# AdaLN block on eight cores: pair sums from raw x by moments, second norm from sums of squares, modulation in nine groups, four weight units in the first pass

## The chip, the cores and the metric

The kernel runs as one program on all 8 cores of a Trainium2 chip, with no exchange between them. Each core has an engine for matmuls (TensorE, PE in the profile), three elementwise engines (VectorE = DVE, ScalarE = ACT, GpSimd = POOL), a sync engine (SP) that issues all the transfers here, and 16 DMA engines. The metric is device time in microseconds of the slowest core, the median of several runs.

## The reference

x is [2, 2048, 1024], two batch rows of 2048 tokens with 1024 features. A conditioning vector gives six vectors of 1024 per batch row: shift, scale and gate for each of two branches.

```python
mod = (silu(c) @ wmod).reshape(2, 6, 1, -1)
sa, ca, ga, sb, cb, gb = mod[:, 0], ..., mod[:, 5]
ga = (2*(ga >= 0) - 1) * maximum(abs(ga), 0.25)      # gb likewise
h = layernorm(x) * (1 + ca) + sa
x = x + ga * attn(h)
h = layernorm(x) * (1 + cb) + sb
x = x + gb * ffn(h)
# attn: per feature l, q = h[:, :, l] is 2 x 2048;
#   softmax(q q^T / sqrt(2048)) is 2 x 2, mixes the two batch rows; result h + mix
# ffn: silu(h Wg^T) * (h Wu^T), then Wd^T; 2752 hidden features
```

So the attention needs, for each feature, the sums over all 2048 tokens of h, of its square, and of the product of the two batch rows. The layer norms run over the 1024 features of a token.

## The kernel before

**Tiling.** A core owns 256 tokens of each batch row, 512 columns in all (T). For the sums over tokens it reads all of x: 16 pairs of tiles, a pair being 128 tokens of both batch rows, 1 MB. The order of pairs is rotated so that its own tokens are pairs 4 and 5. Everything after the sums works on its own 512 tokens, features on partitions, in 8 blocks k of 128 features (KD).

**The pairs** (loop over NPAIR = 16). The ring xt has 8 tiles. VectorE takes statistics of a pair (L473, L476); ScalarE the root (L346); VectorE the reciprocal, the shift (L489) and the normalisation of batch row 0 in place (L494); ScalarE that of row 1 (L353). ScalarE and GpSimd square the normalised tiles (L361, L302), GpSimd multiplies the two rows (L307, cross). TensorE sums over tokens with a stationary matrix that has one column of ones (to_row0, to_row1; L741, L749), accumulating in PSUM banks 0 and 1. The own pairs are also transposed on TensorE, raw and normalised (turn_own, L724), four pieces each, which ScalarE copies out (keep_own, L339) into x_f and xhat_f. SP loads pair i + 8 when pair i's sums and product are done, and for the own pairs when their normalised turn is done (L243 to L248).

**The modulation.** wmod comes in 12 parts of 2 MB, 512 columns each. modulate(j) (L762) is TensorE work per part; a group of parts is then copied to SBUF (keep_rows, L390), turned to features on partitions (turn_rows, L773) and taken by VectorE (take, L524). Before, there are four groups, of 4, 2, 4 and 2 parts: sa with ca, ga, sb with cb, gb. Parts 0 to 3 stand behind sums 5, 9, 13 and 15. The last group, gb, is multiplied on VectorE during the tiles of the feed-forward (gb_products).

**The middle.** The sums are copied and turned (L512, L383, L814), VectorE runs a chain of small operations over 16 columns to the 2 x 2 softmax and to three coefficients, which are multiplied by the gate (L516 to L587). VectorE and ScalarE build the residual in x_f (L596, L401), with additions on GpSimd and VectorE (L314, L602). The token means for the second norm come from sums over features on TensorE (L787), as soon as the addends are known; the mean is spread over partitions (L781), subtracted (L609), squared (L408), summed, rooted, inverted (L622), spread again. xd is then scaled and shifted to x_raw.

**The feed-forward.** Each fp32 operand is split in a high and a low part (x_hi, x_lo, w_hi, w_lo), and a product is three matmuls: hi x hi, hi x lo, lo x hi. Weights come as 43 units of 512 KB, two per tile of 128 hidden features, in a ring of 5; ScalarE casts the high part (L414), VectorE subtracts the low one (L614), for unit 1 GpSimd (L318). Tile 0 is run by blocks k as x_hi and x_lo appear, two units per block (L864 to L876, the first pass). Tiles 1 to 21 are dense (L889 to L893). Then the down projection in 16 units (L917 to L920), and the output.

Each engine's instructions are in the order in which they stand in its function, and wait on semaphores.

## Time and profile before

| | us |
|---|---|
| median of 3 runs | 500.41 |
| lowest, highest run | 499.12, 525.46 |
| span of the profiled execution, slowest core | 495.2 |
| spans of the 8 cores | 491.3 to 495.2 |

The page gives the profiled execution's own time by its span alone: first to last instruction of core 7. What lies around the span is 3.9 us to the fastest run and 5.2 us to the median. Busy shares of the span: TensorE 91% (448.2 us), VectorE 50%, ScalarE 36%, GpSimd 13%. Read the profile in three stretches: up to about 90 us the pairs, up to about 130 us the middle, and from there the feed-forward.

### The profile page before, as it was taken

To read this page: it belongs to the slowest core of one execution; us is meant where nothing else is said; L and a number is where in the kernel's file an instruction comes from. 1 tells how busy PE (TensorE), PEld (TensorE's weight loads), DVE (VectorE), ACT (ScalarE), POOL (GpSimd) and SP (SyncE) were. 2 spreads that over 40 slices of the span, in tenths; PEclk is the share of its full clock that TensorE was granted. 3 is DMA by queue.
4 is the path that set the end of the run, shared out by engine and by line. 5 is a ranking of instruction groups with operands and counts; after the bars stand their busy time and mean duration, and the time that the engine had idled before them with its cause. 6 is when DMAs were issued, how large, how long until landed. Compare 5 with 4: busy or idle time off the path is not lost.

```text
span 495.2 us, 5897 instructions; the slowest of 8 cores (491.3 to 495.2 us)
## 1 busy us (share of the span) xinstructions
PE 448.2 (91%) x2424; PEld 330.0 (67%) x2424; DVE 248.0 (50%) x395; ACT 179.7 (36%) x228; POOL 66.7 (13%) x45
## 2 busy tenths in 40 slices
PE   0389588978689999999999999999999999999997
PEld 0134122443468888888888878888888777788775
DVE  2899999497973456614356643343425332322100
ACT  2598777364572322214333222232424121221100
POOL 1357677142320000000000000000000000000000
PEclk9999987997899999999999999999999999999999
DMA  7999999999522222273322224323006334234000
GB/s 219 342 334 338 338 334 345 332 336 337 196 82 90 85 87 85 85 255 120 135 85 86 85 85 145 143 92 130 35 1 234 102 115 135 73 129 138 21 23 21
DMA packets 14140, 78.59 MB, mean 159 GB/s; under 512 B 1824, under 2 KB 1952, under 8 KB 10528
## 3 DMA queue, kind: packets, MB, share of 16 engines
q1 hardware_dynamic: 14112, 78.21, 46.7%
q8 instruction: 19, 0.31, 0.2%
q14 instruction: 9, 0.07, 0.0%
HBM read 76.10 MB, written 2.10 MB: 158 GB/s over the span
## 4 chain that ended last, share of the span: by engine, by line
PE 75%; DVE 8%; ACT 1%; issue 1%; DVEq 0%; ACTq 0%
PE ps L891 15%; PE ps L893 15%; PE ps L892 15%; PE ps L920 8%; PE ps L917 8%; PE ps L919 8%; DVE x_f L596 2%; PE ps L741 1%; PE ps L762 1%; DVE x_raw L638 1%; DVE xd L624 1%; PE ps L773 1%; DVE xd L609 1%; DVE w_lo L614 1%; DVE bn L473 1%
## 5 line engine op out<-in xcount | busy, mean ns | idle before, releaser
L891 PE MATMUL ps<-x_hi,w_hi 128*128 128x512 f32 x328 | 127.9, 390 | 0.8 <-DVE w_lo L614 0.8
L893 PE MATMUL ps<-x_hi,w_lo 128*128 128x512 f32 x328 | 127.6, 389 | 0.0
L892 PE MATMUL ps<-x_lo,w_hi 128*128 128x512 f32 x328 | 127.6, 389 | 0.0
L614 DVE TENSOR_TENSOR w_lo<-w_raw,w_hi 128x1024 fp32r<-128x1024 f32 x42 | 51.4, 1230 | 68.6 <-ACT w_hi L414 68.0
L891 PEld LDWEIGHTS ps<-x_hi,w_hi 128*128 128x128 f32 x328 | 61.6, 188 | 14.7 <-DVE w_lo L614 1.2
L892 PEld LDWEIGHTS ps<-x_lo,w_hi 128*128 128x128 f32 x328 | 61.6, 188 | 12.8
L893 PEld LDWEIGHTS ps<-x_hi,w_lo 128*128 128x128 f32 x328 | 61.6, 188 | 12.7
L920 PE MATMUL ps<-h_hi,d_lo 128*128 128x512 f32 (+1 forms) x176 | 69.3, 394 | 0.0
L917 PE MATMUL ps<-h_hi,d_hi 128*128 128x512 f32 x176 | 69.2, 393 | 0.0
L414 ACT CAST w_hi<-w_raw 128x1024 fp32r<-128x1024 f32 x43 | 45.1, 1054 | 64.0 <-DMA w_raw<-wgu 63.6
L741 PE MATMUL ps<-xt,unit 128*32 128x512 f32 x128 | 37.7, 723 | 32.4 <-ACT sq L361 32.0
L919 PE MATMUL ps<-h_lo,d_hi 128*128 128x512 f32 x168 | 65.4, 389 | 0.0
L649 DVE TENSOR_TENSOR d_lo<-d_raw,d_hi 128x1408 fp32r<-128x1408 f32 x16 | 26.0, 1626 | 61.8 <-ACT d_hi L436 61.7
L441 ACT ACTIVATE h_raw<-ps 128x512 f32<-128x512 f32 (+1 forms) x22 | 13.2, 600 | 92.9 <-PE ps L893 92.9
L436 ACT CAST d_hi<-d_raw 128x1408 fp32r<-128x1408 f32 x16 | 22.0, 1377 | 67.7 <-DMA d_raw<-wdn 67.7
L473 DVE BATCH_NORM_STATS2 bn<-xt 128x6 f32<-128x512 f32 x64 | 39.6, 682 | 11.8 <-DMA xt<-x 10.5
L741 PEld LDWEIGHTS ps<-xt,unit 128*32 128x32 f32 x128 | 8.1, 123 | 54.2 <-issue 54.2
L676 DVE TENSOR_TENSOR h_raw<-ps,h_raw 128x512 f32<-128x512 f32 (+1 forms) x22 | 15.2, 692 | 57.4 <-ACT h_raw L441 57.4
L307 POOL TENSOR_TENSOR cross<-xt 128x1024 f32<-128x1024 f32 x16 | 38.9, 2433 | 33.2 <-ACT xt L353 24.8
L920 PEld LDWEIGHTS ps<-h_hi,d_lo 128*128 128x128 f32 (+1 forms) x176 | 33.0, 187 | 9.4 <-issue 2.8
L917 PEld LDWEIGHTS ps<-h_hi,d_hi 128*128 128x128 f32 x176 | 33.0, 188 | 8.3 <-issue 1.7
L741 PE MATMUL ps<-sq,unit 128*32 128x512 f32 x128 | 37.7, 725 | 0.0
(124 smaller groups left out, 414.5 us busy)
## 6 DMA issues: line engine op xcount, KB each, us to landing
wm<-wmod SPq DMA_DIRECT2D x12, 2048.0 KB, 18.7
w_raw<-wgu SPq DMA_DIRECT2D x42, 512.0 KB, 4.2
xt<-x SPq DMA_DIRECT2D x16, 1024.0 KB, 15.1
d_raw<-wdn SPq DMA_DIRECT2D x16, 704.0 KB, 4.8
out<-x_f SPq DMA_DIRECT2D x8, 256.0 KB, 4.3
w_raw<-wgn SPq DMA_DIRECT2D x1, 512.0 KB, 4.4
eye_t<-eye SPq DMA_DIRECT2D x1, 64.0 KB, 8.1
ct<-cT SPq DMA_DIRECT2D x1, 8.0 KB, 8.4
```

Source lines behind the costliest of these rows:

```text
L307: g.tensor_tensor(cross[i % CROSS_RING][:], xt[i % XRING][:, 0, :], xt[i % XRING][:, 1, :], ALU.mult).then_inc(cross_done, 1)
L414: s.copy(w_hi[m % W_RING][:], w_raw[m % W_RING][:]).then_inc(whi_done, 1)
L473: v.bn_stats(bn[i % 2][:, n, h, :], xt[i % XRING][:, n, h * HALF:(h + 1) * HALF]).then_inc(bn_done, 1)
L614: v.tensor_tensor(w_lo[m % W_RING][:], w_raw[m % W_RING][:], w_hi[m % W_RING][:].bitcast(F32), ALU.subtract).then_inc(w_done, 1)
L649: v.tensor_tensor(d_lo[u % D_RING][:], d_raw[u % D_RING][:], d_hi[u % D_RING][:].bitcast(F32), ALU.subtract).then_inc(d_done, 1)
L741: ins = mm(ps[q * QP:(q + 1) * QP, SUMS[h], :], to_row0, of[:, h * HALF:(h + 1) * HALF], start=i == 0, stop=i == NPAIR - 1 and (q + h) % 2 ...
L891: mm(bank, hi[:, w], x_hi[:, k, :], start=k == 0, stop=False)
L892: mm(bank, hi[:, w], x_lo[:, k, :], start=False, stop=False)
L893: ins = mm(bank, lo[:, w], x_hi[:, k, :], start=False, stop=k == KD - 1)
L917: mm(bank, hi[:, w], h_hi[:, t, :], start=t == 0, stop=False)
L919: mm(bank, hi[:, w], h_lo[:, t, :], start=False, stop=False)
L920: ins = mm(bank, lo[0:n, w], h_hi[0:n, t, :], start=False, stop=t == NTILE - 1)
```

## The change

- **Pairs.** Nothing is normalised for the sums. The tiles of raw x, their squares and their products are multiplied by stationary matrices of four columns (pick, NCOEF = 4): for each token 1/std, -2 mean/var, -mean/(std std') and their like, so that the rows of PSUM hold the moments of the normalised tokens. Terms that don't depend on the feature are added up apart (constant, constants) and spread by one matmul with ones. VectorE makes the coefficients per batch of two pairs (BATCHES; the last two have one pair), after the statistics of the pair that follows, in operations on one column. Squares have a ring of four; GpSimd squares row 1 of pairs 4, 5, 7, 8, 9, 10. Only the own pairs are normalised, by ScalarE, for xhat_f. A pair's raw turn now stands directly ahead of its sums, the normalised one ahead of the sums four pairs later.
- **Modulation.** Nine groups: sa with ca by halves of the features, ga by halves, sb with cb by quarters, gb. The attention is computed per half. Its result (att) is built without the gate; the gate multiplies it into x_f at last (residual). wmod's columns are reordered on the host to match. Part 0 is loaded after pair 11. A fifth buffer lies at the end of the ring's memory.
- **Second norm.** Sum of x and sum of squares over features, variance as their difference, limited at 0 from below; 1/std and the shift are spread, one after the other.
- **First pass.** Four units (EARLY = 4, tiles 0 and 1) per block k, in PSUM banks 0 to 3. The last three parts of sb and cb are multiplied and turned inside it. Unit 5 has a buffer of its own (SPARE). GpSimd subtracts units 1 and 2, VectorE 0 and 3 and all of x_lo.
- gb's products move from tiles 2 and 9 to 4 and 11, its rows, copy, turn and take by two tiles.

```diff
-PART_COUNTS = (4, 2, 4, 2)
+PART_COUNTS = (2, 2, 1, 1, 1, 1, 1, 1, 2)
+BATCHES = ((0, 2), (2, 4), (4, 6), (6, 8), (8, 10), (10, 12), (12, 14), (14, 15), (15, 16))
+SLOT_OF_PART = (0, 1, 2, 3, 0, 1, 2, 4, 2, 4, 2, 2)
...
+            def coefs(b):
+                dve.wait_ge(std_done, b + 1)
+                dve.wait_ge(eps_added, b + 1)
+                first, end = BATCHES[b]
+                v.reciprocal(pick[:, first:end, 0:4, 0], ...).then_inc(inverted, 1)
+                dve.wait_ge(inverted, b + 1)
+                for i in range(first, end):
+                    v.tensor_scalar(pick[:, i, 4, 3:4], pick[:, i, 0, 0:1], pick[:, i, 1, 0:1], None, ALU.mult).then_inc(product_done, 1)
+                    for n in range(NB):
+                        ins = v.tensor_scalar(pick[:, i, n, 1:2], mv[:, i, n, 0:1], pick[:, i, 2 + n, 0:1], -2.0, ALU.mult, ALU.mult)
...
             for i in range(NPAIR):
+                squares(i)
+                if i + 1 == BATCHES[BATCH_OF[i]][1]:
+                    root(BATCH_OF[i])
+                if is_own(i):
+                    keep_own(x_f, (i - FIRST_OWN) * PIECES)
+                if is_own(i - 3):
+                    normalise(i - 3)
+                if is_own(i - 5):
+                    keep_own(xhat_f, (OWN + i - 5 - FIRST_OWN) * PIECES)
...
             for i in range(NPAIR):
+                if is_own(i):
+                    pe.wait_ge(x_loaded[i % XRING], 16 * (i // XRING + 1))
+                    turn_own((i - FIRST_OWN) * PIECES)
+                if is_own(i - 4):
+                    pe.wait_ge(xhat_own, i - 4 - FIRST_OWN + 1)
+                    turn_own((OWN + i - 4 - FIRST_OWN) * PIECES)
                 sums(i)
...
+            v.tensor_scalar(var_f[:], var_f[:], 0.0, EPS, ALU.max, ALU.add).then_inc(var_done, 1)
...
+            pe.wait_ge(whi_done, EARLY)
             for k in range(KD + 1):
                 if k < KD:
                     pe.wait_ge(xhi_done, k + 1)
-                    for m in units_of(0):
+                    for m in range(EARLY):
                         mm(ps[:, m, :], w_hi[m][:, k * P:(k + 1) * P], x_hi[:, k, :], start=k == 0, stop=False)
+                q = k // KQ + 1
+                if q < NQ:
+                    if k % KQ == 0:
+                        modulate(FIRST_PART[G_B + q])
+                    else:
+                        turn_rows(G_B + q)
```

## Rows read from the trace of the kernel before

**Rows 1.** The page: span, granted TensorE clock in 40 slices, GB/s in 40 slices.
```profile
span 495.2 us, 5897 instructions; the slowest of 8 cores (491.3 to 495.2 us)
...
PEclk9999987997899999999999999999999999999999
...
GB/s 219 342 334 338 338 334 345 332 336 337 196 82 90 85 87 85 85 255 120 135 85 86 85 85 145 143 92 130 35 1 234 102 115 135 73 129 138 21 23 21
```

**Rows 2.** Chain of waits, 79 to 95 us; columns: start us, us, engine, line.
```profile
79.00 3.64 PE ps L741 x16
...
85.34 3.43 PE ps L741 x32
...
88.78 0.86 PE ps L749 x8
...
89.63 1.72 PE ps L762 x16
...
91.35 1.88 PE ps L814 x16
...
95.44 0.08 DVE tmp L548
```

**Rows 3.** Timeline, 14 to 26 us; start us, us, engine, line, tiles, idle before.
```profile
14.11 2.47 DVE L473 BATCH_NORM_STATS2 bn<-xt 128x6 f32<-128x512 f32 x4 [3.58 <-DMA xt<-x]
...
16.50 0.33 DVE L476 BATCH_NORM_AGGREGATE mv<-bn 128x2 f32<-128x12 f32 x2
...
23.94 2.12 PEld L724 LDWEIGHTS ps<-eye_t,xt 128*128 128x128 f32 x16 [1.66 <-DMA xt<-x]
```

**Rows 4.** Timeline, 80 to 85 us, VectorE and GpSimd.
```profile
80.17 1.90 POOL L302 TENSOR_TENSOR sq<-xt 128x1024 f32<-128x1024 f32 x1 [0.82 <-DVE xt L494]
...
80.20 1.88 DVE L489 SCALAR_TENSOR_TENSOR shift<-mv,rstd 128x1 f32<-128x1 f32 x1
...
82.00 2.95 DVE L494 TENSOR_SCALAR xt<-xt,mv,rstd 128x1024 f32<-128x1024 f32 x1
...
82.02 2.38 POOL L307 TENSOR_TENSOR cross<-xt 128x1024 f32<-128x1024 f32 x1
```

**Rows 5.** Groups by line and form: busy us, mean ns | idle before.
```profile
L361 ACT ACTIVATE sq<-xt 128x1024 f32<-128x1024 f32 x26 | 26.3, 1051 | 0.2
```

**Rows 6.** Timeline, 94 to 110 us.
```profile
94.23 0.26 DVE L524 COPY mod<-ps 128x16 f32<-128x16 f32 x2 [0.76 <-PE ps L773]
...
99.76 0.17 DVE L583 TENSOR_TENSOR coef_pad<-tmp,tmp 128x16 f32<-128x16 f32 x1
...
101.21 1.92 PE L762 MATMUL ps<-wm,silu_pad 128*32 128x512 f32 x16 [0.20 <-DMA wm<-wmod]
...
101.76 8.02 ACT L401 ACTIVATE scaled<-xhat_f,coef_pad 128x256 f32<-128x256 f32 x16 [2.65 <-DVE coef_pad L587]
```

**Rows 7.** Chain of waits, one multiply-add and one dense matmul.
```profile
109.48 0.35 DVE x_f L596
...
155.84 0.23 PE ps L891
```

**Rows 8.** Timeline, 120 to 147 us.
```profile
122.81 0.95 DVE L622 RECIPROCAL rstd_f<-std_f 128x128 f32<-128x128 f32 x1 [2.36 <-ACT std_f L417]
...
124.74 1.16 PE L781 MATMUL ps<-rstd_f,rows_of 128*128 128x128 f32 x8
...
126.50 2.34 POOL L318 TENSOR_TENSOR w_lo<-w_raw,w_hi 128x1024 fp32r<-128x1024 f32 x1 [11.87 <-ACT w_hi L414]
...
127.02 1.84 DVE L631 TENSOR_SCALAR cb<-mod 128x16 f32<-128x16 f32 x1
...
130.30 0.98 PE L864 MATMUL ps<-x_hi,w_hi 128*128 128x512 f32 x2 [3.61 <-ACT x_hi L430]
...
145.34 0.50 PE L891 MATMUL ps<-x_hi,w_hi 128*128 128x512 f32 x1 [0.79 <-DVE w_lo L614]
```

**Rows 9.** DMA issues on the page: count, KB each, median us to landing.
```profile
w_raw<-wgu SPq DMA_DIRECT2D x42, 512.0 KB, 4.2
```

More of the change, by code:

```diff
@@ L120, in small @@
         return t
[L122 removed]
+    mod_rows.append(small("mod_rows8", [HALF]))
     unit = small("unit", [QP + 1])
@@ L131, in build @@
     bn = [small(f"bn{r}", [NB, NHALF, 6]) for r in range(2)]
-    mv = [small(f"mv{r}", [NB, 2]) for r in range(2)]
-    std = [small(f"std{r}", [NB]) for r in range(2)]
-    rstd = [small(f"rstd{r}", [NB]) for r in range(2)]
-    shift = [small(f"shift{r}", [1]) for r in range(2)]
+    mv = small("mv", [NPAIR, NB, 2])
+    spreads = small("spreads", [NPAIR, 2, NB])
+    shift_own = small("shift_own", [OWN, NB])
+    constant = small("constant", [NSTAT, NPAIR])
+    constants = small("constants", [NSTAT])
+    constants_all = small("constants_all", [NSTAT])
     rows_of = small("rows_of", [NQUARTER, P])
@@ L212, in load_part @@
             def load_part(j):
-                before = [i for i in range(j) if slot_of(i) == slot_of(j)]
+                before = [i for i in range(j) if SLOT_OF_PART[i] == SLOT_OF_PART[j]]
                 if before:
@@ new lines, in _, with square_of @@
+            s.activation(eps_root[:], eps_t[:], ACT.Sqrt)
+            keep_rows(2)
+            for k in range(KH, KD):
+                scaled(k)
+            def w_hi_cast(m):
+                act.wait_ge(w_loaded[w_slot(m)], 16 * w_loads(m))
+                s.copy(w_hi[w_slot(m)][:], w_raw[w_slot(m)][:]).then_inc(whi_done, 1)
+            def square_of(k):
+                act.wait_ge(x2_done, k + 1)
+                s.activation(xsq[:, k, :], x_f[:, k, :], ACT.Square).then_inc(xsq_done, 1)
@@ new lines, in _ @@
+            for k in range(KH):
+                if k == 2:
+                    keep_rows(3)
+                square_of(k)
+            w_hi_cast(0)
+            w_hi_cast(1)
+            for k in range(KH, KD):
+                square_of(k)
+            act.wait_ge(x_summed, 1)
+            s.activation(square_f[:], ps[:, X_SUM, 0:P], ACT.Square, scale=1.0 / D).then_inc(mean_squared, 1)
+            w_hi_cast(2)
+            act.wait_ge(var_done, 1)
+            s.activation(std_f[:], var_f[:], ACT.Sqrt).then_inc(std2_done, 1)
@@ L430, in _ @@
                 s.copy(x_hi[:, k, :], x_raw[:, k, :]).then_inc(xhi_done, 1)
-            for m in range(2, W_RING):
+            for m in range(EARLY, SPARE + 1):
                 w_hi_cast(m)
@@ new lines, in take_halves, with take_quarter @@
+            def take_halves(group, first, h):
+                cols = columns_of(group, PART_COUNTS[group], NCOL, "p (c i n) -> p i n c")
+                for i in range(PART_COUNTS[group]):
+                    ins = v.tensor_copy(mod[:, first + i, :, half_of(h)], cols[:, i])
+                ins.then_inc(taken, 1)
+                dve.wait_ge(taken, group + 1)
+            def take_quarter(q):
+                cols = columns_of(G_B + q, 2, KQ, "p (i c n) -> p i n c")
+                for i in range(2):
+                    ins = v.tensor_copy(mod[:, 3 + i, :, q * KQ:(q + 1) * KQ], cols[:, i])
+                ins.then_inc(taken, 1)
+                dve.wait_ge(taken, G_B + q + 1)
+                v.tensor_scalar(cb1[:, :, q * KQ:(q + 1) * KQ], mod[:, 4, :, q * KQ:(q + 1) * KQ], 1.0, None, ALU.add).then_inc(mod_b_done, 1)
@@ new lines, in residual @@
+            def residual(h):
+                for k in range(h * KH, (h + 1) * KH):
+                    for n in range(NB):
+                        ins = v.scalar_tensor_tensor(x_f[:, k, batch(n)], att[:, k, batch(n)], gate[:, 0, n, k:k + 1],
+                                                     x_f[:, k, batch(n)], ALU.mult, ALU.add)
+                    ins.then_inc(x2_done, 1)
+            dve.wait_ge(own_kept, OWN_PIECES)
+            attention(0)
+            attention(1)
+            dve.wait_ge(att_done, KD)
```

706 lines of the change are left out of this document (362 added, 344 removed).

## The prediction

> **What bounds the kernel now.** I read the page first, then the chain of waits, then the timeline of the first 160 us by engine. The page gives a span of 495.2 us, TensorE at full clock in nearly every slice behind the eleventh, and DMA at about 335 GB/s up to the tenth [rows 1]: a first part that loads and normalises, and a second that is matmuls alone. From 145.34 us on they run without a gap worth naming, so the end is fixed by when the dense matmuls begin and how many are left. I therefore follow three moments. T0, all sums over the pairs done: 88.78 + 0.86 = 89.6 us [rows 2]. S, first matmul of the first pass: 130.30 [rows 8]. And the start of tile 2: tile 1 starts at 145.34 [rows 8] and has 48 matmuls, and in its pass each adds 0.227 to the chain, shown as 0.23 [rows 7] (10.9), so 156.3. So T0 to S is 40.7 and S to tile 2 is 26.0. What comes behind tile 2 (the same 936 matmuls, the down projection, one transfer of 2 MB a few tiles later) I leave equal: there every weight is ready before its tile in both kernels.
>
> The span lies 3.9 us under the fastest run and 5.2 under the median of 500.4. The sum is a difference of spans, put on the median.
>
> **Stage one, to T0.** Removed from VectorE: the 1024-wide normalisation, 0.80 when free and 2.95 when not, and the two-tensor shift, 1.88 at worst [rows 4]. From 14.11 to the end of the aggregates at 16.83 is 2.72 of statistics [rows 3]; with the new wait behind them I take 2.8. Added per batch of two: an add of eps (0.17), a reciprocal (0.2 with its wait) and ten one-column multiplies at 0.08 start to start, the pitch of independent small ones [rows 2]: 1.1 us. VectorE alone needs 14.1 + 15 x 2.8 + 8 x 1.2 = 66 us.
>
> But the ring of tiles is slower. Loads of x land every 3.1 us (1.05 MB at 335 GB/s) [rows 1], pair 4 at 23.9 [rows 3], so VectorE has the coefficients of pairs 2 and 3 at 28.4. TensorE sums two pairs in 3.43 + 0.86 = 4.3 warm [rows 2], to 32.7, and turns pair 4 (2.1 [rows 3]) to 34.7. ScalarE stands in the copies of those pieces (35.2), and the squares (1.05 each [rows 5]) and the root of the next batch are queued behind them: root at 36.6, coefficients 37.7. The same round again (sum, turn pair 5, copy, three squares, root) gives 46.4 for pairs 6 and 7. TensorE sums them to 50.7; the normalised pair 4 is turned and copied only behind ScalarE's two normalisations, to 54.0, and pair 5 to 58.0. Pairs 12 and 13 are loaded behind just that. A transfer of 0.5 MB lands 4.2 after issue [rows 9], one of 1 MB so 5.8: pair 12 at 59.8, pair 13 at 63.8, pair 15 at 70.0. The coefficients of pairs 12 and 13 follow the statistics of 14 (66.9 + 2.8 + 1.1 = 70.9). Then TensorE has 4.3 for these two pairs, 1.72 for a part of the modulation, 3.4 + 0.9 for the last two: **T0 = 81.3, 8.3 earlier**. A cold clock in these 10 us, as behind the gap before 79.00 where 16 records took 3.64 and not 1.7 [rows 2], costs up to 3 (upper end).
>
> The add of eps covers four columns in SBUF. A shift that met a GpSimd square waited its 1.88 out [rows 4]; GpSimd now has 16 products and 6 squares, some 49 us, nearly back to back from 28 on. I expect about 1 us per batch there, but VectorE has that slack while it waits for the root: nothing in the sum, 2 at the upper end.
>
> **Stage two, T0 to S.** Part 1 of the modulation 1.72, the turn of sums and rows from 91.35 until the take at 94.23, with gaps: 4.8 (now 4.6) [rows 2, 6]. Chain of small VectorE work from mod to coefficients: 94.23 to 99.93 is 5.7, with a copy of rows inside that goes to ScalarE, so about 5.2 [rows 6]; half as many columns don't shorten it, as each takes its fixed 0.17. It is now run twice. ScalarE's scaling is 1.0 us per k (8.02 / 8) [rows 6], VectorE one multiply-add pair (0.35 each [rows 7]) behind: 5.1 per half. Two halves: 20.6. Gate and residual, again two halves: take 0.4, four linked ops 0.8, eight multiply-adds 2.9: 8.2. Last square and its sum 1.1. Variance, root, reciprocal (0.95) 2.1, then two spreads of 1.16 in a row and gaps 2.6 [rows 8]. Then on TensorE part 6 (1.72), kept 0.7, turned 1.0, taken 0.6, x_raw and x_hi 1.4: 5.5. Sum 44.9. GpSimd now subtracts w_lo 1 and 2 right behind VectorE's w_lo 0. That is where the two-operation step on var_f comes, from SBUF to SBUF; its nearest row is cb1 at 127.02, which took 1.84 and not 0.17 against such a subtraction of 2.34 [rows 8]. Add 2.0 (bounds 0 and 2.3). The Trainium skill, "SBUF — State Buffer", section "Who interferes with whom", says such operations and GpSimd's exclude each other for whole instructions; the rows agree. **46.9, 6.2 longer**: what is gone (the x_f sums, the mean, its subtraction, xd's squares) was partly hidden, and halves double a chain of fixed costs.
>
> Data isn't late: part 6 had landed by 101.2 behind six parts and all of x [rows 6], and TensorE asks for the new part 6 near 121. S = 81.3 + 46.9 = 128.2.
>
> **Stage three, S to tile 2.** 96 matmuls at 0.227: 21.8. In between three parts (5.2) and three turns (2.7) on TensorE, before hidden in front of S. Each turn is followed by only 1.8 of matmuls, while take, cb1, x_raw and x_hi need 2.1: 0.3 three times. Tile 2 uses tile 0's banks, so it waits for silu and product, 0.7 past the last matmul. **31.3, 5.3 longer**; before, the first pass crawled at VectorE's pace but did one tile less. Halved clock at its start: 0 to 2. VectorE has some 6.1 per quarter and TensorE 8.1, so TensorE sets the pace. Parts 8 and 9 are issued only behind the parts before them in their buffers; at about 9 us for an idle 2 MB transfer (4.2 + 1.5 MB at 335 GB/s [rows 1, 9]) they come 2 to 4 us before their turn.
>
> Sum: -8.3 + 6.2 + 5.3 = +3.2; span 498.4, against the median **503.6 us**.
>
> The rest at once: 4-column stationary tiles stream the same 512 columns, so nothing; the other memsets, the product of ones and the constants lie beside sums or statistics; parts 7 to 9 are past the point where bandwidth counts.
>
> **Rivals.** *Early sums.* If the turns and ring waits don't bite, VectorE's own pace gives pair 14's coefficients at 62 and T0 at 72.4: -8.9, so 494.7; without the GpSimd collision 492.7, and 485 to 500 with the bounds. For it: nothing of the turns is in the chain of waits of now. Against: now the turns of raw x run two pairs ahead of the sums, afterwards directly in front of them, and ScalarE's copies stand in front of a root that the next coefficients need. Chance 0.28.
>
> *One-column multiplies that lose to GpSimd.* Place: the ten multiplies of each batch. If they take the shared ports too, each waits out a GpSimd instruction whenever one is queued, as the normalisation at 82.00 lost again right behind the shift [rows 4]. A batch would stop for two or three instructions of 1.90 and 2.38, some 5.5; in six batches 33, less slack and what runs GpSimd dry, about 15: 519. It decides from 6 us on. The Trainium skill, "VectorE: DVE Perf Modes", section "Mode 2×_2P — use both read ports for one tensor", lets one-source operations take both ports if the outer count is even, or odd and equal on both sides. No run here shows which case one column is. Chance 0.15.
>
> *Late parts in the first pass.* If parts 8 and 9 come 4 us late each (a queue that is less empty than I take it), with a cold clock: +8, 511. Chance 0.11.
>
> Left for the forecast: 0.46, with 498 to 510 as its own range.
>
> **Numbers.** A measurement of this kernel tells a change from none at about 2%, 490.4 and 510.4. Below the first lies half of the early case and little else: 0.16. Above the second the whole second rival and some of the third: 0.21. Within: 0.63. The range of 488 to 515 leaves out a third of the early case and the second rival.
>
> **What would show it.** T0 near 81 with pair 12 landing near 60; ScalarE waiting in its copies around 33 and 40; 47 from T0 to S; var_f's step at about 2 us; the first pass at 31 with TensorE dense. Wrong if the last sums are done before 75 or behind 88, if one-column multiplies last over 1 us, or if tile 2 waits for more than the product.

## The result

| | before | changed |
|---|---|---|
| median of the runs, us | 500.46 | 519.84 |
| lowest, highest | 499.12, 525.46 | 516.69, 521.54 |
| ratio, 95% interval | | 1.040 [1.0355, 1.0446] |
| profiled run, span of the slowest core | 495.2 | 517.6 (run 519.48) |
| spans of the 8 cores | 491.3 to 495.2 | 506.2 to 517.6 |

The changed kernel is slower by 4%. The forecast was 503.6 with a range of 488 to 515; the measured 519.84 lies above both. In some executions, whatever the kernel, the cores of a die run at a lower granted clock and the time is some per cent longer: ratios are made without the slowest of these, of e9 the stretches are read on cores 4 to 7, and of e19, where eight of nine runs are such, the ninth is read.

On the three moments of the prediction, slowest core against slowest core:

| us | before | predicted | after (core 3) | after, 8 cores |
|---|---|---|---|---|
| T0, last sums done | 89.6 | 81.3 | 92.7 | 83.0 to 92.7 |
| T0 to S, first matmul of the first pass | 40.7 | 46.9 | 49.5 | 48.0 to 50.6 |
| S to tile 2 | 26.0 | 31.3 | 33.7 | 33.7 to 34.8 |
| tile 2 to the end | 338.9 | 338.9 | 341.7 | 338.9 to 342.7 |

Of the 22.4 us that the span grew, 3.1 lie before T0 where 8.3 were to be won, 8.8 in the middle, 7.7 in the first pass, 2.8 behind.

The page of the changed kernel; its slices are 12.9 us. Against [rows 1] the rate of the transfers falls in the fourth and fifth slices, and the granted clock is below full for most of the first ten, and in the 32nd (401 to 414 us).

```profile
span 517.6 us, 5737 instructions; the slowest of 8 cores (506.2 to 517.6 us)
...
PEclk9987878876889999999999999999999899999999
...
GB/s 256 337 337 212 82 275 294 246 312 349 124 254 98 95 188 166 82 85 133 144 208 82 81 120 125 91 184 81 82 0 193 107 109 84 128 133 97 56 20 21
```

Busy time of the engines in stretches of core 3 (PE, PE loads, VectorE, ScalarE, GpSimd, then granted clock, DMA share, GB/s). Nothing is transferred from 48 to 60 us, while VectorE and GpSimd work on:

```profile
48.00:52.00 4.00, 1.87 (x17) 0.43 (x16) 3.00 (x14) 4.00 (x6) 3.39 (x2) 0.87 0.02 8
52.00:56.00 4.00, 4.00 (x32) 0.79 (x25) 3.96 (x7) 3.49 (x5) 4.00 (x3) 0.70 0.00 0
56.00:60.00 4.00, 3.22 (x32) 1.93 (x28) 3.93 (x18) 2.64 (x5) 4.00 (x3) 1.00 0.02 4
...
64.00:68.00 4.00, 1.95 (x20) 0.32 (x12) 3.22 (x10) 3.80 (x4) 1.87 (x1) 1.00 0.59 190
68.00:72.00 4.00, 2.93 (x16) 0.56 (x20) 2.64 (x12) 1.70 (x1) 2.13 (x2) 0.51 1.01 258
```

The timeline of ScalarE, VectorE and SP there (idle time before, with what ended it, in brackets). Both engines stand where the prediction put them: ScalarE in the copies of an own pair, with the root queued behind, VectorE waiting for that root. Pair 12 is issued at 58.76:

```profile
33.76 2.16 ACT L382 COPY x_f<-ps 128x512 f32<-128x512 f32 x4 [7.61 <-PE ps L822]
37.15 0.20 DVE L550 RECIPROCAL pick<-spreads 128x8 f32<-128x8 f32 x1 [3.28 <-ACT spreads L397]
43.43 0.59 ACT L382 COPY x_f<-ps 128x512 f32<-128x512 f32 x1 [6.37 <-PE ps L822]
48.97 0.20 DVE L550 RECIPROCAL pick<-spreads 128x8 f32<-128x8 f32 x1 [2.60 <-ACT spreads L397]
53.17 2.02 DVE L543 TENSOR_SCALAR spreads<-mv 128x4 f32<-128x4 f32 x1
58.76 5.87 SPq L286 DMA_DIRECT2D xt<-x  x4
64.68 30.53 SPq L257 DMA_DIRECT2D wm<-wmod  x5
```

The chain of waits (start, us, what). Sixteen sums took 3.60 at half clock (1.7 at full). At 53.20 and 76.89 the chain stands in an add of eps on VectorE ("issue"). Pair 13 was issued at 63.36, pair 14 landed at 74.02, part 3 of the modulation at 109.46:

```profile
38.75 3.60 PE ps L835 x16
...
53.20 1.90 issue
...
63.36 0.33 SPq L286
...
63.80 10.22 DMA xt<-x
74.11 2.47 DVE bn L534 x4
...
76.89 1.99 issue
79.85 0.58 DVE pick L559 x4
80.47 5.31 PE ps L835 x32
...
88.36 3.48 PE ps L835 x32
92.22 17.24 DMA wm<-wmod
109.50 3.41 PE ps L859 x16
...
123.82 6.25 PE ps L886 x120
130.80 0.98 DVE var_f L721
...
133.16 3.55 PE ps L880 x16
136.71 1.90 PE ps L859 x16
...
142.22 1.24 PE ps L942 x4
143.47 3.40 PE ps L859 x16
...
174.51 0.61 ACT h_raw L502
175.14 0.70 DVE h_raw L772
175.89 0.50 PE ps L973
```

### The profile page after: what moved, and what is told of

Same layout as the page of the kernel before. It is cut to its first block, busy times and chain, and to the rows that moved or that the text cites. A ratio compares the mean times of both kernels' runs of the same rounds, so it can differ in the third digit from the quotient of the medians.

```text
span 517.6 us, 5737 instructions; the slowest of 8 cores (506.2 to 517.6 us)
## 1 busy us (share of the span) xinstructions
PE 462.9 (89%) x2338; PEld 334.1 (65%) x2338; DVE 246.3 (48%) x525; ACT 166.1 (32%) x209; POOL 55.6 (11%) x38
## 4 chain that ended last, share of the span: by engine, by line
PE 79%; DMA 8%; DVE 6%; ACT 3%; issue 2%; SPq 1%; DVEq 0%; ACTq 0%
PE ps L973 13%; PE ps L975 13%; PE ps L974 13%; PE ps L1002 8%; PE ps L999 8%; PE ps L1001 7%; PE ps L835 5%; DMA xt<-x 4%; DMA wm<-wmod 3%; PE ps L859 3%; DVE bn L534 2%; PE ps L942 2%; PE ps L957 1%; PE ps L958 1%; PE ps L886 1%
## 5 line engine op out<-in xcount | busy, mean ns | idle before, releaser
L973 PE MATMUL ps<-x_hi,w_hi 128*128 128x512 f32 x312 | 121.7, 390 | 0.5 <-DVE h_raw L772 0.5
L975 PE MATMUL ps<-x_hi,w_lo 128*128 128x512 f32 x312 | 121.4, 389 | 0.0
L974 PE MATMUL ps<-x_lo,w_hi 128*128 128x512 f32 x312 | 121.4, 389 | 0.0
L835 PE MATMUL ps<-xt,pick 128*4 128x512 f32 x128 | 40.3, 782 | 34.9 <-DVE pick L559 34.9
L973 PEld LDWEIGHTS ps<-x_hi,w_hi 128*128 128x128 f32 x312 | 58.6, 188 | 13.8 <-DVE h_raw L772 1.8
L975 PEld LDWEIGHTS ps<-x_hi,w_lo 128*128 128x128 f32 x312 | 58.6, 188 | 12.3
L974 PEld LDWEIGHTS ps<-x_lo,w_hi 128*128 128x128 f32 x312 | 58.6, 188 | 12.1
L835 PEld LDWEIGHTS ps<-xt,pick 128*4 128x4 f32 x128 | 6.3, 101 | 62.1 <-issue 44.8
L534 DVE BATCH_NORM_STATS2 bn<-xt 128x6 f32<-128x512 f32 x64 | 39.4, 677 | 10.6 <-DMA xt<-x 10.6
L835 PE MATMUL ps<-sq,pick 128*4 128x512 f32 x128 | 40.3, 782 | 0.0
L1002 PEld LDWEIGHTS ps<-h_hi,d_lo 128*128 128x128 f32 (+1 forms) x176 | 33.6, 191 | 9.5 <-issue 2.9
L999 PEld LDWEIGHTS ps<-h_hi,d_hi 128*128 128x128 f32 x176 | 33.6, 191 | 8.4 <-issue 1.5
L1001 PEld LDWEIGHTS ps<-h_lo,d_hi 128*128 128x128 f32 x168 | 32.1, 191 | 6.3
## 6 DMA issues: line engine op xcount, KB each, us to landing
xt<-x SPq DMA_DIRECT2D x16, 1024.0 KB, 10.4
```

The source lines that it names most:

```text
L534: v.bn_stats(bn[i % 2][:, n, h, :], xt[i % XRING][:, n, h * HALF:(h + 1) * HALF]).then_inc(bn_done, 1)
L835: ins = mm(ps[q * QP:q * QP + NCOEF, SUMS[h], :], pick[:, i, q, :], of[:, h * HALF:(h + 1) * HALF], start=i == 0, stop=i == NPAIR - 1 and ...
L973: mm(bank, hi[:, w], x_hi[:, k, :], start=k == 0, stop=False)
L974: mm(bank, hi[:, w], x_lo[:, k, :], start=False, stop=False)
L975: ins = mm(bank, lo[:, w], x_hi[:, k, :], start=False, stop=k == KD - 1)
L999: mm(bank, hi[:, w], h_hi[:, t, :], start=t == 0, stop=False)
```

## The experiments

All are edits of the changed kernel and were timed in three rounds beside the kernel before (the last in five). Before had medians of 496.7 to 497.4 there and 500.46 beside the changed kernel, which was not timed again: so a difference of 0.006 in ratio to the changed kernel's 1.040 says nothing, and the stretches of the traces are read first. One table first, from the profiled execution of each: the median over the cores of the start of the last product's matmul (0.6 us short of T0), of the stretch from there to S, and of the two behind. The last column is the time over that of before.

| kernel | last sums | to S | to tile 2 | to the end | ratio |
|---|---|---|---|---|---|
| before | 86.5 | 41.4 | 25.9 | 338.9 | 1 |
| changed | 87.0 (82.4 to 92.1) | 50.2 | 34.2 | 341.1 | 1.040 |
| e1_own_late | 85.1 (84.5 to 88.2) | 50.3 | 33.6 | 339.1 | 1.039 |
| e2_raw_ahead | 91.7 (87.4 to 96.0) | 50.7 | 34.2 | 339.1 | 1.050 |
| e3_two_units | 85.6 (81.9 to 89.7) | 50.8 | 37.1 | 338.9 | 1.043 |
| e4_part_first | 86.7 (82.1 to 89.4) | 47.5 | 34.6 | 338.9 | 1.031 |
| e5_parts_early | 87.0 (86.2 to 89.6) | 48.9 | 33.7 | 339.9 | 1.040 |
| e6_root_first | 83.2 (78.3 to 96.3) | 50.4 | 33.8 | 338.9 | unclear |
| e7_three | 81.6 (78.6 to 84.7) | 46.8 | 34.6 | 339.3 | 1.022 |
| e9_eps_by_columns | 85.2 (83.2 to 86.6) | 50.8 | 34.6 | 339.0 | unclear |
| e10_filled | 86.5 (82.4 to 88.5) | 48.6 | 33.7 | 339.1 | 1.032 |
| e11_five | 77.8 (76.2 to 80.7) | 47.5 | 34.3 | 339.6 | unclear |
| e12_six | 79.2 (76.5 to 80.5) | 46.4 | 34.2 | 339.2 | 1.017 |
| e13_root_and_eps | 78.0 (75.3 to 82.1) | 50.2 | 33.7 | 338.9 | 1.021 |
| e14_quarters_early | 78.1 (77.0 to 80.2) | 57.0 | 29.7 | 339.9 | 1.025 |
| e15_nine | 77.3 (76.1 to 80.7) | 56.0 | 29.7 | 339.4 | 1.022 |
| e16_eps_root_part | 78.7 (74.7 to 81.7) | 46.1 | 33.7 | 338.9 | 1.014 |
| e17_split | 78.2 (76.0 to 82.0) | 41.0 | 34.6 | 339.1 | 1.0005 |
| e18_no_split | 78.5 (77.3 to 80.3) | 43.7 | 33.6 | 339.9 | 1.007 |
| e19_part7_early | 78.6 (76.6 to 81.0) | 44.9 | 37.8 | 339.0 | 1.029 |

(Before and e3 run tile 1 densely; 10.9 us of it are added to S to tile 1. Of e9 cores 4 to 7 are read. Some expectations speak of own pairs 4 to 7 or 8 to 11: there are two of them, 4 and 5, or 8 and 9.)

### Own pairs later, turns earlier

`FIRST_OWN = 8` instead of 4:

> The changed kernel with its own tokens as pairs 8 and 9 in place of 4 and 5, so that no load of x waits for a turn. Theory 1 (the turns of the own pairs hold back the loads of pairs 12 and 13; DMA stood still for 12 us there): the stop goes, the last sums end 10 to 14 us earlier, near 80 on the slowest core, and the time falls by 8 to 14 us, to 506 to 512. Rival A (the pairs are held by VectorE's pace and the halved clock of TensorE anyway): the stop moves into TensorE, the last sums end at most 4 us earlier, time 516 to 520. Rival B (what is won is given back later, as the parts of the modulation have only been loaded when they were): sums 10 us earlier, but the first pass no more than 4 earlier.

Measured 516.61 us, ratio 1.0389 [1.0321, 1.0457]. Pair 12 was issued at 37.8 and all of x by 50.3, and the last sums came only 2 us sooner. The same round trip stands between other pairs now, and what was won on the transfers of x is lost again, as the parts' loads wait for the last sums (core 7):

```profile
37.83 12.49 SPq L286 DMA_DIRECT2D xt<-x  x4
50.37 40.93 SPq L257 DMA_DIRECT2D wm<-wmod  x5
```

So the standstill of the transfers is an effect; that it costs the time by itself is refuted.

The raw turns two pairs ahead of the sums, as in the kernel before:

```diff
-                if is_own(i):
+                if is_own(i + 2):
```

> The changed kernel with the raw turns (and their copies) of the own pairs two pairs ahead of their sums, as in the kernel before; the rest stands. Theory 1 in its narrow form (ScalarE stands in the copies ahead of the root of the next batch, twice): the coefficients of pairs 4 and 5 come 3 us earlier and those of 6 and 7 another 3 to 5, and the time falls by 4 to 8 us, to 512 to 516. If it is the turn of the normalised tiles alone that holds the loads, the time falls by under 2 us. If neither matters, no change.

522.34 us, 1.0504 [1.0486, 1.0523]: slower than the changed kernel. The turn of pair 4 stands behind the sums of pair 1, and its copies (28.70 to 30.75 in core 0's chain) stand ahead of the squares of pair 3 (30.76) and of the root of pairs 2 and 3 (32.56). The wait is the same, one batch earlier; on core 0 pair 12 is issued at 64.09, and four cores have their last sums at 95 to 96. Turns and copies moved together here; e6 below moves the copies on ScalarE alone.

### Two units, and the part ahead of the spreads

`EARLY = 2`, with the low parts of units 2 and 3 taken out of the first pass:

> The changed kernel with two units in the first pass and not four (undoes that part; the three parts of the modulation stay inside). If four units hide the pace at which the blocks are made (24 us or more), this is slower by 2 to 6 us: 522 to 526, the first pass 24 to 28 us and tile 1 behind it. If the pass is held by the parts and turns inside it and not by matmuls, the pass of two units takes nearly as long as that of four (30 or more) and the loss is 8 to 11 us. If four units were a loss, it is faster.

518.67 us, 1.0425 [1.0404, 1.0445]. S to tile 2 grows from 34.2 to 37.1: four units are worth some 3 us, and are no part of the loss. The time as a whole can't show so little.

```diff
+            modulate(FIRST_PART[G_B])
             spread(RSTD, rstd_f, inv_done)
             spread(SHIFT, shift_f, shifts_done)
-            modulate(FIRST_PART[G_B])
```

> The changed kernel with the part for the first quarter of sb and cb multiplied ahead of the two spreads (as the kernel before did) and not behind them. Theory 2 (from the last sums to the first pass it is the order on TensorE that costs: the part, its copy and turn stand in the chain, while TensorE idles 3 us ahead of the spreads): time falls by 2 to 4 us, to 516 to 518, and the first matmul of the first pass comes as much earlier after the sums over features. Rival (the part has not landed yet at that point, or VectorE's norm and subtraction need the time anyway): no change within 1 us.

513.03 us, 1.0314 [1.0296, 1.0331]. The middle falls by 2.7 us: part 6 now runs while TensorE waits for the inverse root (2.9 us idle there).

### Transfers, or the order on ScalarE

e5: own pairs 8 and 9, parts 0 and 1 used after pairs 11 and 13, and

```diff
-SLOT_OF_PART = (0, 1, 2, 3, 0, 1, 2, 4, 2, 4, 2, 2)
+SLOT_OF_PART = (0, 1, 2, 0, 3, 1, 2, 4, 2, 4, 2, 2)
...
+            load_part(3)
+            load_part(5)
             sp.wait_ge(pair_summed, NPAIR)
+            load_part(4)
```

> Own pairs last (8 to 11) as in e1_own_late, and the parts of the modulation no longer queue behind the last pair sums: parts 0 and 1 are used after pairs 11 and 13, parts 3 and 5 are loaded into their slots at once, part 4 takes the slot that opens with the last sums. Theory 'transfers': in the kernel before the transfers ran full until 128 us and the first pass started at 126 to 130; after the change they stand still from 48 to 60, at half from 64 to 68 and again from 88 to 93, and the first pass is late by about what was lost. Then this kernel, with no gap left but a few us, starts its first pass at 126 to 131 and ends near 506 to 510 us. Theory 'round trips': root, coefficients, sums, kept rows, turned rows and attention follow one another whatever has been loaded; then the waits for wm in the middle go (5.3 us of them in the changed kernel, each partly covered), and no more than 3 of the 17 us come back: 513 to 515 us, as e1_own_late's 516.6 with the waits taken off.

515.95 us, 1.0396 [1.0334, 1.0459]. In the middle the DMA engines now run out of work (core 1), and it is shorter by 1.3 us only:

```profile
100.00:104.00 4.00, 3.37 (x24) 1.39 (x24) 3.17 (x20) 1.57 (x4) 0.00 (x0) 0.85 0.00 0
```

The last sums stay at 87.0. "Transfers" is refuted as the main cause, in both stages.

e6: the copies of a pair one pair later on ScalarE, behind the next squares and root.

```diff
-                if is_own(i):
-                    keep_own(x_f, (i - FIRST_OWN) * PIECES)
+                if is_own(i - 1):
+                    keep_own(x_f, (i - 1 - FIRST_OWN) * PIECES)
```

> ScalarE copies an own pair's turned raw x one pair later, behind the squares and the root of the next pair, so that a root never queues behind copies that wait for TensorE (7.61 and 6.37 us there in the changed kernel). Own pairs are 4 to 7 as in the changed kernel. Theory 'copies ahead of the root': the coefficients of pairs (4,5) and (6,7) come 4 to 6 us earlier, TensorE is not idle between 33 and 43, pair 12 is issued near 50 instead of 58.8, and the last pair sums are done 6 to 10 us earlier: 508 to 513 us. Rival 'own turns': the pair's slot comes free only with the normalised turn, which stands four pairs behind, and pair 12 is issued no more than 3 us earlier: 515 to 518 us.

No verdict: the runs lie at 513.28 to 568.99. The trace shows one reason. Seven cores have their last sums at 78.3 to 86.0, up to 9 us before the changed kernel's median; core 5 has them at 96.3. There one add of eps, four columns wide, waited out six GpSimd instructions and ended with them at 58.38, and VectorE stood (timeline of core 5, VectorE and GpSimd):

```profile
45.78 1.96 POOL L363 TENSOR_TENSOR sq<-xt 128x1024 f32<-128x1024 f32 x1
46.20 12.18 DVE L543 TENSOR_SCALAR spreads<-mv 128x4 f32<-128x4 f32 x1
47.63 2.42 POOL L358 TENSOR_TENSOR cross<-xt 128x1024 f32<-128x1024 f32 x1
49.95 1.95 POOL L363 TENSOR_TENSOR sq<-xt 128x1024 f32<-128x1024 f32 x1
51.80 2.40 POOL L358 TENSOR_TENSOR cross<-xt 128x1024 f32<-128x1024 f32 x1
54.10 1.95 POOL L363 TENSOR_TENSOR sq<-xt 128x1024 f32<-128x1024 f32 x1
55.95 2.40 POOL L358 TENSOR_TENSOR cross<-xt 128x1024 f32<-128x1024 f32 x1
58.29 1.86 DVE L534 BATCH_NORM_STATS2 bn<-xt 128x6 f32<-128x512 f32 x3
```

The Trainium skill, "SBUF — State Buffer", section "Who interferes with whom", has the two engines share a pair of ports that the first to issue holds for its whole instruction. The blocking is there in the rows; but by that alone the wait would end with the instruction that was running, 1.5 us on, and the rows show that a queue of GpSimd instructions can keep the ports over five more.

> e5_parts_early, e6_root_first and e4_part_first in one kernel. If transfers and copies are two causes, the gains add: about 4 us of the part ahead of the spreads, 7 to 10 of the parts loaded early, 2 to 5 of the roots: 496 to 504 us, beside 497 to 500 of the kernel before. If one cause stands behind the other (all wait for the same chain), the sum falls short and it ends at 506 to 511 us.

e7 is e4, e5 and e6 in one: 508.76 us, 1.0221 [1.0205, 1.0236], in the range of "one cause stands behind the other". The last sums gain 5.4 us (e6 alone 3.8) and the middle 3.4 (e4 alone 2.7); it is e5's 7 to 10 us that are missing.

### The add of eps, and the clock

```diff
-                v.tensor_scalar(spreads[:, i:end, 1, :], mv[:, i:end, :, 1], EPS, None, ALU.add).then_inc(eps_added, 1)
+                for j in range(i, end):
+                    for n in range(NB):
+                        ins = v.tensor_scalar(spreads[:, j, 1, n:n + 1], mv[:, j, n, 1:2], EPS, None, ALU.add)
+                ins.then_inc(eps_added, 1)
```

> The changed kernel with the one VectorE instruction that adds eps to the four (or two) variances of a batch written as four (or two) instructions of one column. In the changed kernel the 128x4 form took 0.17 us where GpSimd stood still and up to 2.2 beside it, 12.18 us once in e6_root_first on one core, where GpSimd ran its instructions back to back from 46.2 to 58.4; the one-column multiplies of the same batch never took over 0.33. Theory 'the eps add loses to GpSimd': the five columns-wide adds lose 5 to 8 us per core in all, VectorE is the engine that stage one waits for, so the last pair sums come 3 to 7 us earlier and the time is 512 to 516 us. Rival 'VectorE has slack there': it waits for roots and for x afterwards in any case, and the time stays at 516 to 519 us. If one-column adds are blocked too, it is 519 or more.

No verdict (512.71 to 543.84), but the last sums come only 1.8 us earlier: alone, this edit does little more than its rival allowed. The first row is the add in the changed kernel, core 3 (durations min/median/max in ns):

```profile
L543 DVE TENSOR_SCALAR spreads<-mv x9: 170/1479/2214, 14.7 to 83.1; 128x4 f32<-128x4 f32 x7, 128x2 f32<-128x2 f32 x2
```

and this the same work by columns, as seven cores of e9 have it (on the eighth the mean is 146 ns):

```profile
L545 DVE TENSOR_SCALAR spreads<-mv 128x1 f32<-128x1 f32 x32 | 2.8, 147 | 0.3
```

32 adds of one column take 2.8 us in all where 9 wide ones took 10.7 (8.4 + 2.3) on core 3 and 5.6 to 9.2 on the others. The Trainium skill, "VectorE: DVE Perf Modes", section "Mode 2×_2P — use both read ports for one tensor", asks for an even outermost count, or equal odd ones: four and two columns were blocked, one column never.

e10 puts 48 matmuls of 128 columns, whose result nobody reads, ahead of TensorE's waits in the middle.

> The changed kernel with 48 matmuls of 128 columns that nobody reads (about 0.22 us each), put ahead of TensorE's waits between the turn of the statistics and the spreads, to keep its clock up. Theory 'clock': in the middle the granted clock stands at half in most of 100 to 140 us, the 120 sums over features take 6.25 us where 3.1 would do, a part's sixteen matmuls 3.4 where 1.7 would do. Warm, three parts, the sums and the spreads give back about 5 us beyond what the fillers cost: 511 to 515 us. Rival: the fillers stand in the way as often as they warm, since what is late in the middle is the transfer, ScalarE's copy or VectorE's arithmetic: 516 to 520 us, and the sums over features still take over 5 us.

514.03 us, 1.0322 [1.0298, 1.0347]. The sums over features ran warm (64 of 276 ns each, where core 3 of the changed kernel has 403), the spreads too (288 and not 441), and the middle fell by 1.6 us. The time is in the range of the clock's theory, but not for its reason: of the 4.6 us by which its stretches are shorter, 1.6 lie in the middle and 2.0 behind tile 2, where variants without these matmuls gain as much. In the middle the clock is a cause, a small one: most of what it slows waits for something else.

```profile
L886 PE MATMUL ps<-x_f,unit 128*32 128x128 f32 x64 | 5.0, 403 | 0.0
```

is the row before, of the changed kernel, and this is e10's:

```profile
L891 PE MATMUL ps<-x_f,unit 128*32 128x128 f32 x64 | 3.3, 276 | 0.1
```

> e7_three (own pairs 8 to 11, parts of the modulation loaded and used early, copies behind the root, quarter 0's part ahead of the spreads; 1.022 of before) with two more edits: the eps add by columns, and the kept rows of the second half's part copied on ScalarE after the first of the eight pieces of att rather than ahead of the last but... that is after the seventh piece pair (3.06 us of pieces stand ahead of that copy in the chain of e7_three). Theory: eps by columns takes 3 to 5 us from stage one, the earlier copy lets attention of the second half run beside the pieces of the first, 3 to 5 us of the middle: 498 to 503 us, ratio 1.00 to 1.01. Rival 'TensorE at half clock and the chain of take, attention, rows sets the middle whatever the order': only stage one gains, 504 to 507 us.

e11 is e7 with the eps add by columns, and `keep_rows(1)` after the first block of att instead of the third. No verdict, runs of 504.28 to 514.75; but all eight cores have the last sums at 76.2 to 80.7. Its middle did not shorten against e7: TensorE waited for part 4 in it, 4.2 us on core 1 and 1.8 on the slowest.

> e11_five with the modulation's part 4 loaded ahead of the last pair sums (in e11_five TensorE waited 4.3 us for it, from the last sums at 77.7 to its landing at 94.0) and part 5 behind them, and 40 matmuls of 128 columns that nobody reads ahead of TensorE's waits in the middle. Theory 'late part and cold clock stand in the middle': the time from the last pair sums to the first pass falls from 47 us to 40 to 43, which is what the kernel before needs (41), and the time is 495 to 500 us, the same as before or better. Rival 'the middle is a chain through VectorE and ScalarE' (attention's 20 small operations, att's pieces, residual, sums): it falls by 2 us at most, 502 to 505 us.

e12 (part 4 ahead of the last sums, 40 unread matmuls): 1.0166 [1.0144, 1.0188], that is 505.5 on the 497.25 of before, above both theories' numbers. The middle fell by 1 us, as the rival had it, but on the slowest core it was again a transfer that ended it: part 6, issued behind the weight units, took 13.33 us from 106.64.

> The changed kernel with its own pairs 4 to 7 kept, and two edits of stage one alone: copies behind the next pair's root (e6_root_first) and the eps add by columns (e9_eps_by_columns). e6_root_first alone had seven cores with the last sums at 78 to 86 us and one at 96, where an eps add stood 12.18 us beside GpSimd. Theory: the eps add was what made it vary; without it all eight cores have their last sums at 77 to 82 us, against 82 to 92 in the changed kernel and the 81.3 predicted, and the time is 506 to 511 us. Rival: the own pair's slot is free late whatever the order, and the last sums stay at 83 or later on half of the cores: 512 to 516 us.

507.24 us, 1.0210 [1.0192, 1.0228]: as the theory had it, with last sums at 75.3 to 82.1 on all cores. These two edits together take 9 us off the median of the last sums, 10 off the slowest core's, and 2 points off the ratio, some 10 us. Alone they took 3.8 (e6) and 1.8 (e9) off that median, so each is worth more with the other. With both, the last sums are at 78.0 where the kernel before has 86.5: 8.5 us earlier, about what the change was to win there.

### What holds the middle

e14: e12's loads, parts 6 to 9 in the middle, in banks and slots of their own:

```diff
-                    if k % KQ == 0:
-                        modulate(FIRST_PART[G_B + q])
-                    else:
+                    if k % KQ:
                         turn_rows(G_B + q)
```

> e12_six without its unread matmuls, and with the modulation's parts 6 to 9 (the four quarters of the second norm's shift and scale) used in the middle rather than in the first pass: 6 and 7 behind part 5, 8 and 9 between the sums over features and the spreads, each into a bank of its own, their rows copied on ScalarE there too; the pass keeps only the turns of rows. Theory 'late parts in the pass': three parts of 16 matmuls (1.7 us warm, up to 2.5 cold) leave the pass, which falls from 33.7 us to 27 to 29; the middle has TensorE idle for about a third of its time and takes them for 0 to 2 us: 497 to 502 us. Rival 'they only change place': the middle grows by what the pass loses, since parts 7 to 9 are late there or stand in front of the sums: 504 to 507 us.

509.54 us, 1.0249 [1.0224, 1.0274], above the ranges of both theories. The pass shrinks by 4.5 us and the middle grows by 10.6 (against e12): the transfers are full up to about 122 us (core 0), and part 9 lands 21 us after its issue (core 0):

```profile
106.02 21.17 DMA wm<-wmod
127.24 3.64 PE ps L865 x16
```

That is what the kernel before lives with, S at 130.30 [rows 8] behind transfers that are full to the tenth slice [rows 1]. Parts in the pass are the good side of the change: they free 6 MB from the middle.

> e14_quarters_early with three small moves in the chain before the first pass: the product w_lo of unit 3 (1.13 us on VectorE between the first normalised tile and x_raw) behind x_raw; GpSimd's w_lo of units 1 and 2 behind the inverse root, since the 128x128 step of var_f took 1.07 to 2.13 us beside them and 0.30 is what the step ahead of it takes; ScalarE's early load of the root's table (1.28 + 0.20 us between the exponentials and att's second half) behind that half. Theory: each stands in the chain of waits of e12_six, so all three count: 3 to 5 us less than e14_quarters_early. Rival: something beside each is late anyway (copies of rows, part 6, spreads), and it is under 1.5 us.

507.79 us, 1.0219 [1.0199, 1.0239], 1.7 us less than e14: nearer to the rival than to the theory.

> e13_root_and_eps (own pairs 4 to 7, copies behind the root, eps add by columns; 1.021 of before) with the part of quarter 0 ahead of the spreads (e4_part_first) and the same three small moves as e15_nine, but with loads and parts in the places they have in the changed kernel. Theory 'the terms add': 4 us for the part, 3 to 4 for the moves: 499 to 501 us. Rival 'the late transfers of parts 3 to 5 hold the middle': what is won behind them counts, what is won ahead doesn't: 502 to 505 us.

503.22 us, 1.0136 [1.0111, 1.0161], in the rival's range. With the loads of the changed kernel the same moves and the early part 6 take 4.1 us off the middle (e13 to e16), the same on every core (45.7 to 46.4).

e17 and e18 differ in VectorE's order alone:

```diff
             attention(0)
             attention(1)
-            dve.wait_ge(att_done, KD)
             for h in range(NHALF):
+                pieces(h)
+                dve.wait_ge(att_done, (h + 1) * KH)
```

where pieces(h) is the loop of att (L675), which before that stood inside attention(h).

> e12_six without its unread matmuls, with the three small moves of e15_nine, with part 6 loaded ahead of the weight units (its landing ended the middle of the slowest core of e12_six, 13.33 us from its issue at 106), and with VectorE's order changed: the coefficients of attention's second half are computed ahead of the pieces of att of the first half, which wait for ScalarE, and each half's pieces are followed by its own gate and residual. Theory 'the middle is a chain through VectorE and ScalarE in program order': it shortens by the 2 to 5 us in which the second half's arithmetic now stands behind the first half's pieces, from e16_eps_root_part's 46 to 40 to 43; with the last sums at 76 to 80 us the time is 494 to 499 us. Rival 'the bytes': part 5, 6 and the weights land no earlier than in e12_six, the middle stays at 45 to 47, 500 to 504 us.

> e17_split with VectorE's order as in the changed kernel (attention's first half and its pieces, then the second half). Against e17_split it gives the price of the program order alone: 2 to 5 us more by the chain's theory, under 1 us by the rival; against e16_eps_root_part (503.2) it gives that of parts 3 to 6 loaded and used early: 0 to 3 us less.

e18: 501.06 us, 1.0066 [1.0039, 1.0093], middle 43.7. e17: 498.04 us, 1.0005 [0.9990, 1.0019], middle 41.0. The theory held at its lower end: 2.7 us of the middle were the second half's arithmetic behind the pieces of the first, and 2.4 (e16 to e18) the parts that are loaded, used and copied earlier, with the own pairs at 8 and 9. With e17 the loss is gone, and a gain is not made. From the chain of e17, core 3: the first part in the pass runs cold, and between the squares and the root stands a cast of weights.

```profile
111.68 0.93 ACT w_hi L460
112.61 0.27 ACT std_f L478
...
122.09 3.57 PE ps L867 x16
```

> e17_split (1.0005 of before) with four more moves at the border of the middle and the pass: part 7 loaded behind part 6 and used ahead of the spreads (in e17_split it stands first in the pass, cold, for 3.57 us, while TensorE waits 1.5 us for the inverse root); unit 2's w_hi on ScalarE behind the root (0.93 us between the squared mean and the root); GpSimd's w_lo behind the first raw product on VectorE (the 1.03 us step of cb stood beside it, 0.18 alone); the rows of part 7 copied there. Theory 'each stands in the chain': the first pass gets 2 to 4 us shorter and its start 0 to 1 us earlier: 494 to 496 us, ratio 0.991 to 0.998, faster than before. Rival: part 7's bytes land behind the sums and push the start of the first pass back by what the pass loses, as in e14_quarters_early: 497 to 499 us.

e19: median 511.76 us, 1.0288 [1.0268, 1.0307]. The profiled run, the one of nine to be read, took 503.64: 5.6 us more than e17's median; the table has 3.9 more in the middle and 3.2 in the pass. Neither the theory nor the rival: SP waits for part 3 before it issues part 7, and the weight units are behind it in its queue. Unit 0 lands at 111.19, and ScalarE's cast of it stands ahead of the second half's squares; in the pass VectorE's low parts now meet GpSimd's (chain, slowest core):

```profile
90.72 20.47 DMA w_raw<-wgu
111.21 1.05 ACT w_hi L462
...
126.24 3.30 DVE w_lo L709
```

Four moves were made in one kernel and there is no run that parts them; the two rows show two of the losses, and the rest stays open.

## Why the prediction was wrong

The step that failed is the sum of stage one, which was to win 8.3 us and lost 3.1: its round trips were priced at full clock, and the add of eps was put at nothing. By stages the sum misses the span by 19.2 us, 11.4 of them here, 2.6 in the middle, 2.4 in the first pass and 2.8 behind. That 519.84 is only 16.2 above the forecast is luck: 5.2 us between span and median were carried over from the kernel before, and the profiled run of the changed kernel has 1.9.

**Stage one: 81.3 predicted, 92.7 on the slowest core.** The mechanism that I put in the sum (copies ahead of the root, pairs 12 and 13 behind the normalised turns) is in the trace, and e6 and e13 show that it costs: with the copies moved and the add of eps by columns the last sums are 9 us earlier. Four terms of it were too small, and together they are the 11.4:
- Issue of pair 13, through which the chain runs: 58.0 predicted, measured 63.36, +5.4 (pair 12: 54.0 and 58.76). The coefficients of pairs 6 and 7 were ready at 50.5 and not at 46.4. "TensorE sums two pairs in 3.43 + 0.86 = 4.3 warm" was taken for all batches; behind each wait of TensorE the clock was at half, 3.60 for sixteen matmuls at 38.75, +1.9. I had priced a cold clock only for the last ten us. From there the chain runs through VectorE, whose add of eps stood for 1.90 us (53.20).
- Pair 14: 66.9 predicted, 74.0 measured, of which 1.7 are new. It landed 10.22 us after its issue, behind pair 13 in the queue. The transfers were priced for a full queue that carries x alone; SP issues parts 1 and 2 right behind pair 15, and the engines moved 190 and 258 GB/s from 64 to 72 us, not 335. Whether the lower rate or the sharing costs it, no run parts.
- Statistics of 14 to the coefficients: 4.0 predicted, 6.4 measured. The add of eps was blocked for another 1.99 us, with no root to wait for: pair 14 was late, so the chain ran through VectorE. So "VectorE has that slack: nothing in the sum" failed twice in this chain, 3.9 us together, where 2 was the upper end.
- The last stretch on TensorE: 10.4 predicted, 12.3 measured, with 5.31 us for the first 32 matmuls. It lay within the "up to 3" for a cold clock.

**The middle: 46.9 predicted, 49.5 measured.** The sum puts the end of att 25.4 behind T0 (4.8 to the take, 20.6 for the halves), 118.1 on this core, and it ended at 118.4. The chain came there another way, through the landing of part 3; but e16, whose chain meets no transfer in between, takes 25.0 for the same on core 6, so the size was right. Past it the residual and the last sums over features should have ended at 127.7 and ended at 130.1, +2.4, as 120 of them ran at half clock (6.25 us in the chain); variance, root and inverse took 3.0 and not 4.1, as the step on var_f took 0.98 in all where 2.0 had been added for GpSimd, -1.1; the two spreads 3.6 and not 2.6, +1.0. Part 6 to S is 5.5, as predicted. "Data isn't late" was true for part 6, which I looked at, and false for part 3, which landed at 109.46; e5 shows that this costs about 1 us.

**The first pass: 31.3 predicted, 33.7 measured.** The first part in it ran cold (3.40 and not 1.72), and the granted clock was 0.68 from 144 to 148 us; that had been put at 0 to 2 and taken as nothing. The product is the last that tile 2 waits for (DVE L772 in the chain, 175.14), as predicted, but silu (0.61) and product (0.70) follow one another, so that tile 2 starts 1.4 behind the last matmul of the pass and not 0.7.

**Behind tile 2:** +2.8 where nothing was expected, and the change is not shown to be its cause. On core 3 TensorE was busy but for some 0.5 us, and in the four stretches of 4 us from 400 us on the granted clock was 0.85, 0.81, 0.81 and 0.82, and full on both sides, which makes 2.8 us of clock:

```profile
404.00:408.00 4.00, 4.00 (x16) 2.84 (x15) 2.96 (x4) 0.50 (x1) 0.00 (x0) 0.81 0.01 1
```

Cores 2 to 7 of this execution have such stretches and take 340.9 to 342.7 from tile 2 to the end; cores 0 and 1 have none and take 339.0 and 338.9, as the kernel before. The 0.5 us are a wait for VectorE at 328 us, whose chain begins with a weight unit that took 5.35 us to land at 318. What lowers the clock stays open.

**The rivals.** *One-column multiplies that lose to GpSimd* gave 519, and the time was 519.8, but its mechanism is refuted: none of these multiplies took over 0.22 us on core 3. It was the neighbour with four columns that lost, 9 us in all on that core. *Early sums*: 72.4 was not reached even without the queue (75.3 at best, e16). *Late parts in the first pass*: TensorE has no wait for a part there in the changed kernel.

So the mechanisms were on the list, and nearly all sizes were short in the same direction: 3 us for a cold clock at one place and 2 for the eps add were upper ends, the add went past its own, and the clock was cold at four places besides (the sums at 38.75, the sums over features, the spreads, the first pass). The range ended 4.8 us too soon.

## What to carry to other kernels

When a chain passes through several engines once per batch, look for what stands ahead of each link in program order: two lines moved on ScalarE and one instruction written by columns gave back 10 us, where earlier loads by themselves (e5) gave 1.3 us of the middle and nothing that the time shows. A short VectorE operation on two or four columns was not short beside a busy GpSimd here; one column at a time it was. And before work is moved to where an engine idles, add up the bytes that have to land by then, and look at what is behind the new load in the queue.

## What the runs showed of the hardware

- A VectorE instruction of 0.17 us took 12.18 us while GpSimd ran six queued instructions end to end. On the 72 cores of nine kernels that have it, the longest of the others are two of 3.4 us (e7) and else 2.35. What makes it lose several times in a row is open.
- Behind most waits of TensorE of some microseconds the next sums ran at the lower of its two levels (1.2 and 2.4 GHz): the mean granted clock of the 4 us stretches from 36 to 56 us was 0.50 to 0.87, and 48 unread matmuls in the waits brought the sums over features from 403 to 276 ns each.
- In the profiled run of the changed kernel six cores had stretches of 5 to 15 us at a granted clock of 0.81 far into the dense matmuls, with TensorE busy all the while; none of the other nineteen traces has one behind tile 2.
